# Vision tower of two layers: first mamba's E through TensorE, expert weights fetched ahead, merged class experts, pipelined norms

### Which function is being tuned?

```python
h = tok(x, W_proj, b_proj)                       # patches to tokens
h = h + mamba(layernorm(h))                      # "first mamba": cumulated sums of dB_u * E, over E + 1e-12
h = h + class_and_patch_experts(layernorm(h))    # 6 class tokens: 2 experts pairs each; 30 patch tokens: 1 MLP
h = h + towers(layernorm(h))                     # 24 layers of bidirectional mamba, then rms norm
h = h + routed_experts(layernorm(h))             # 8 experts, top 2, and one shared

# in the first mamba
dA_cumsum = exp(flip(cumsum(flip(dA_shift, 1), axis=1), 1))              # E
x_ss = cumsum(dB_u * dA_cumsum, axis=1) / (dA_cumsum + 1e-12)
y = einsum('bldn,bln->bld', x_ss, C) + xi * Dp
# class experts
for i in range(6):
    out = stack([gelu(tok_i @ A1_W[a] + A1_b[a]) @ A2_W[c] + A2_b[c] for a, c in PAIRS[i]])
    cls_outs.append(sum(out * gates(softmax(tok_i @ G_W[i]))))
# routed experts
routed = sum(comb[:, e] * (silu(x @ Wg[e].T) * (x @ Wu[e].T)) @ Wd[e].T for e in range(8))
out = routed + (silu(x @ sg.T) * (x @ su.T)) @ sd.T
```

### What does the change do?

The copy of E to PSUM goes from ScalarE to TensorE, as products with the identity. The norms get two sets of buffers; mean, subtraction and square of a block stand ahead of the previous block's end, and ScalarE loads one table set at the start. Weights of the class and patch experts are fetched in norm n1, those of the routed experts in norm nf, each tile with its own semaphore. Products of the class experts that share weights are merged into one with more columns. The routed experts' gate weights go to DRAM and come back by broadcast transfers into a double buffer.

```diff
 # first_mamba, ScalarE
-            def copy(b, n):
-                g = NST * b + n
-                act.wait_ge(s["E_done"], g + 1)
-                wait(act, s["X_done"], g - 1)
-                act.activation(E[:, n % 2, 0:WD], Es[:, fold(n), n % HELD, :], ACT.Copy).then_inc(s["copied"], 1)
...
 # first_mamba, TensorE
+            def hand_over(b, n):
+                g = NST * b + n
+                pe.wait_ge(s["E_done"], g + 1)
+                wait(pe, s["X_done"], g - 1)
+                for lo in range(0, WD, BANK):
+                    hi = min(lo + BANK, WD)
+                    last = pe.matmul(E[:, n % 2, lo:hi], B.ident[:], Es[:, fold(n), n % HELD, lo:hi],
+                                     start=True, stop=True)
+                last.then_inc(s["copied"], 1)
...
+            hand_over(0, 0)
             for b in range(NB):
                 for n in range(NST):
+                    if NST * b + n + 1 < NB * NST:
+                        hand_over(*divmod(NST * b + n + 1, NST))
                     here = [at for at in pieces(n, b) if at[0] in FIRST_PAIRED]
                     for at in here[:1]:
                         piece(*at)
...
 # normalise (before: one block after the other; sq, veps, lnv, rstd and the PSUM tile single)
+            if centre:
+                means(0)
+            for blk in range(NBLK):
+                if centre and blk + 1 < NBLK:
+                    means(blk + 1)
+                variances(blk)
...
+            act.preload_act_table_set(TABLES)
+            square(0)
+            for blk in range(NBLK):
+                if blk + 1 < NBLK:
+                    square(blk + 1)
                 act.wait_ge(var_done, done + blk + 1)
...
+            if centre:
+                subtract(0)
+            for blk in range(NBLK):
+                if centre and blk + 1 < NBLK:
+                    subtract(blk + 1)
+                finish(blk)
...
 # class_experts, TensorE, first layer; the second is merged in the same way, over the pairs that share w2
-                    for j, i in enumerate(members[x]):
-                        for k in range(ND):
-                            last = pe.matmul(ps1[:, number % 2, j * IMAGES:(j + 1) * IMAGES],
-                                             w1[:, x, k, m * 128:(m + 1) * 128], class_token(B.r, k, i),
-                                             start=(k == 0), stop=(k == ND - 1))
+                    for k in range(ND):
+                        last = pe.matmul(ps1[:, number % 2, 0:len(members[x]) * IMAGES]
+                                         .rearrange("p (j b) -> p j b", b=IMAGES),
+                                         w1[:, x, k, m * 128:(m + 1) * 128], class_tokens(B.r, k, members[x]),
+                                         start=(k == 0), stop=(k == ND - 1))
...
 # routed_experts
+            @block.sync
+            def _(sp):
+                sp.dma_start(kept, comb[:]).then_inc(s["comb_kept"], 16)
+                sp.wait_ge(s["comb_kept"], 16)
+                for b in range(NBLK):
+                    wait(sp, s["weighed"], (b - 1) * NEX * NF)
+                    src = kept[:, b * TB:(b + 1) * TB]
+                    sp.dma_start(cw[:, b % 2], src.unsqueeze(0).broadcast_to([128, NEX, TB])).then_inc(cw_in[b % 2], 16)
...
                 for b in range(NBLK):
-                    for e in range(NEX):
-
-                        wait(pe, s["cw_done"], TT + b * NEX + e)
-                        if e == 0 and b > 0:
-                            pe.wait_ge(s["hid_done"], b * STEPS)
-                        for hf in range(2):
-                            last = pe.matmul(gu[:, 0, hf, 0:HB], pick[:, e, :], comb[:, cols(b, hf)],
-                                             start=True, stop=True)
-                        last.then_inc(s["cw_full"], 1)
-                    pe.wait_ge(s["cw_done"], TT + (b + 1) * NEX)
...
 # build
+        with ExitStack() as held:
+            ew = ExpertWeights(nc, held, a)
+            normalise(nc, B, "n1", B.h, B.r, True, fetch=ew.fetch)
+            class_experts(nc, B, ew)
+            patch_expert(nc, B, ew)
         normalise(nc, B, "n2", B.h, B.r, True)
         towers(nc, B, stack("t_"), depth)
+        with ExitStack() as held:
+            rw = RoutedWeights(nc, held, a)
+            normalise(nc, B, "nf", B.r, None, False, a["nf"], B.h, fetch=rw.fetch)
+            normalise(nc, B, "n3", B.h, B.r, True)
+            routed_experts(nc, B, rw)
         store(nc, B, out)
```

More of the change, by code:

```diff
@@ L117, in _, with flat @@
                                       b[:, m:m + 1], None, ALU.add).then_inc(added, 1)
+def flat(tile):
+    if len(tile.shape) == 2:
+        return tile[:]
+    names = "abcd"[:len(tile.shape) - 1]
+    return tile[:].rearrange(f"p {' '.join(names)} -> p ({' '.join(names)})")
 def sharpen_root(dve, y, v, spare, done, before):
@@ L127, in sharpen_root, with normalise @@
     dve.wait_ge(done, before + 3)
-def normalise(nc, B, tag, src, dst, centre, weight_d=None, add_to=None):
+def normalise(nc, B, tag, src, dst, centre, weight_d=None, add_to=None, fetch=()):
     with ExitStack() as ctx:
         sb = lambda n, s, d=F32: ctx.enter_context(nc.sbuf_tensor(tag + n, s, d))
[L135 to L138, removed]
+        sq = sb("sq", [KD, 2, ND, TB])
+        veps = sb("veps", [KD, 2, TB])
+        lnv = sb("lnv", [KD, 2, TB])
+        rstd = sb("rstd", [KD, 2, TB])
         nw = sb("nw", [KD, ND])
-        ps = ctx.enter_context(nc.psum_tensor(tag + "ps", [128, 2, 2, BANK], F32))
-        mean, var = ps[0:KD, 0, :, 0:HB], ps[0:KD, 1, :, 0:HB]
+        ps = ctx.enter_context(nc.psum_tensor(tag + "ps", [128, 2, 2, 2, BANK], F32))
         w_in, mean_done, centred, squared, var_done, logged, rooted, refined, scaled = (
@@ L150, in normalise, with mean, var @@
         work = dst if centre else src
-        if weight_d is not None:
+        def mean(blk):
+            return ps[0:KD, 0, blk % 2, :, 0:HB]
+        def var(blk):
+            return ps[0:KD, 1, blk % 2, :, 0:HB]
+        if weight_d is not None or fetch:
             @block.sync
             def _(sp):
-                sp.dma_start(nw[:], weight_d).then_inc(w_in, 16)
-                sp.wait_ge(w_in, 16)
+                if weight_d is not None:
+                    sp.dma_start(nw[:], weight_d).then_inc(w_in, 16)
+                for tile, source, loaded in fetch:
+                    sp.dma_start(flat(tile), source).then_inc(loaded, 16)
+                if weight_d is not None:
+                    sp.wait_ge(w_in, 16)
@@ L158, in _, with means @@
         @block.tensor
         def _(pe):
-            for blk in range(NBLK):
-                if centre:
-                    wait(pe, centred, ND * (done_c + blk))
-                    for hf in range(2):
-                        for k in range(ND):
-                            last = pe.matmul(ps[0:KD, 0, hf, 0:HB], B.mean_w[:],
-                                             src[:, k, blk * TB + hf * HB:blk * TB + (hf + 1) * HB],
-                                             start=(k == 0), stop=(k == ND - 1))
-                    last.then_inc(mean_done, 1)
-                pe.wait_ge(squared, done + blk + 1)
-                wait(pe, logged, 2 * (done + blk))
+            def means(blk):
+                if blk >= 2:
+                    pe.wait_ge(centred, ND * (done_c + blk - 1))
@@ L171, in _ @@
                 for hf in range(2):
                     for k in range(ND):
-                        last = pe.matmul(ps[0:KD, 1, hf, 0:HB], B.mean_w[:], sq[:, k, hf * HB:(hf + 1) * HB],
+                        last = pe.matmul(ps[0:KD, 0, blk % 2, hf, 0:HB], B.mean_w[:],
+                                         src[:, k, blk * TB + hf * HB:blk * TB + (hf + 1) * HB],
                                          start=(k == 0), stop=(k == ND - 1))
-                last.then_inc(var_done, 1)
+                last.then_inc(mean_done, 1)
@@ new lines, in variances @@
+            def variances(blk):
+                pe.wait_ge(squared, done + blk + 1)
+                if blk >= 2:
+                    pe.wait_ge(logged, 2 * (done + blk - 2) + 1)
+                for hf in range(2):
+                    for k in range(ND):
+                        last = pe.matmul(ps[0:KD, 1, blk % 2, hf, 0:HB], B.mean_w[:],
+                                         sq[:, blk % 2, k, hf * HB:(hf + 1) * HB], start=(k == 0), stop=(k == ND - 1))
+                last.then_inc(var_done, 1)
@@ L177, in _, with square @@
+            if centre:
[4 more added lines that the diff above has]
+                variances(blk)
         @block.scalar
         def _(act):
-            for blk in range(NBLK):
+            def square(blk):
                 if centre:
                     act.wait_ge(centred, ND * (done_c + blk + 1))
-                wait(act, var_done, done + blk)
-                act.activation(sq[:], work[:, :, cols(blk)], ACT.Square).then_inc(squared, 1)
+                if blk >= 2:
```

(153 more changed lines are left out.)

54 lines of the change are left out of this document (21 added, 33 removed).

### Where does the old version spend its time?

The page is one execution under the profiler, slowest core; times in us unless marked ns, Lnnn a source line. Parts: engine busy times, 40 slices in busy tenths (PEclk is TensorE's granted clock), DMA queues, the critical chain, the costliest instruction groups (busy, mean ns, idle before and its releaser), DMA issues. The chain is left out here.

```text
span 19733.0 us, 188314 instructions
## 1 busy us (share of the span) xinstructions
PE 17533.9 (89%) x54582; PEld 9889.0 (50%) x54582; DVE 17496.0 (89%) x12183; ACT 12743.8 (65%) x25437; POOL 17596.1 (89%) x9862
## 2 busy tenths in 40 slices
PE   6679999999998998989999999999998989999979
PEld 3355545455554554545545455554554545555446
DVE  5649999999999999999999999999999999999932
ACT  6736666666666666666666666666666666666621
POOL 5539999999999999999999999999999999999910
PEclk7779999999999999999999999999999999999979
DMA  1113333333333333333333333333333333333310
GB/s 57 50 46 107 106 107 106 106 107 106 106 106 107 105 107 107 106 107 106 106 107 107 106 106 107 106 107 107 105 107 107 106 107 106 107 106 107 106 31 4
DMA packets 950637, 1930.80 MB, mean 98 GB/s; under 512 B 119772, under 2 KB 136296, under 8 KB 949064
## 3 DMA queue, kind: packets, MB, share of 16 engines
q1 hardware_dynamic: 949608, 1918.75, 35.0%
HBM read 1902.09 MB, written 16.22 MB: 97 GB/s over the span
## 5 line engine op out<-in xcount | busy, mean ns | idle before, releaser
L460 POOL TENSOR_TENSOR tw_W<-tw_dtu,tw_Bs 128x864 f32<-128x864 f32 x6144 | 12231.0, 2017 | 45.8 <-DVE tw_E L684 45.1
L752 PE MATMUL tw_y<-tw_G,ident 128*128 128x512 f32 (+1 forms) x24576 | 10317.6, 551 | 1404.1 <-DVE tw_G L696 802.3
L563 ACT ACTIVATE tw_E<-tw_dt,tw_A 128x288 f32<-128x288 f32 x17280 | 7756.3, 492 | 2901.4 <-DVE tw_G L696 2760.6
L684 DVE TENSOR_TENSOR_SCAN tw_E<-tw_E,tw_W 128x864 f32<-128x864 f32 x4224 | 8250.2, 1953 | 379.1 <-ACT tw_E L563 312.5
L752 PEld LDWEIGHTS tw_y<-tw_G,ident 128*128 128x128 f32 x24576 | 4574.7, 195 | 6247.4 <-issue 3539.4
L696 DVE TENSOR_TENSOR tw_G<-tw_E,tw_Cs 128x864 f32<-128x864 f32 x4224 | 4459.4, 1056 | 471.0 <-DVE tw_E L684 14.6
L469 POOL TENSOR_TENSOR tw_G<-tw_G,tw_Cs 128x864 f32<-128x864 f32 x1536 | 3095.6, 2015 | 359.5 <-DVE tw_G L682 353.8
L682 DVE TENSOR_TENSOR_SCAN tw_G<-tw_E,tw_W 128x864 f32<-128x864 f32 x1536 | 2990.4, 1947 | 48.8 <-ACT tw_E L563 48.2
L793 PE MATMUL tw_pairs<-tw_upad,tw_diag 128*128 128x288 f32 x9216 | 2475.3, 410 | 0.5 <-ACT tw_upad L606 0.5
L793 PEld LDWEIGHTS tw_pairs<-tw_upad,tw_diag 128*128 128x128 f32 x9216 | 1736.0, 189 | 666.9 <-ACT tw_upad L606 41.0
L620 ACT ACTIVATE tw_ucz<-tw_pairs,tw_vecs 128x288 f32<-128x288 f32 x1152 | 573.1, 498 | 1519.9 <-PE tw_pairs L793 1518.6
(11 more groups left out here) (236 smaller groups left out, 11199.5 us busy)
## 6 DMA issues: line engine op xcount, KB each, us to landing
tw_Bs<-tw_kept SPq DMA_DIRECT2D x3072, 288.0 KB, 4.4
tw_Cs<-tw_kept SPq DMA_DIRECT2D x3072, 288.0 KB, 3.6
fm_Bs<-fm_kept SPq DMA_DIRECT2D x64, 288.0 KB, 4.3
fm_Cs<-fm_kept SPq DMA_DIRECT2D x64, 288.0 KB, 3.6
tw_w_in<-in_t_w_in SPq DMA_DIRECT2D x24, 576.0 KB, 5.4
tw_kept<-tw_dbc SPq DMA_DIRECT2D x384, 36.0 KB, 2.6
em_x<-in_xT SPq DMA_DIRECT2D x4, 1728.0 KB, 8.2
tw_w_out<-in_t_w_out SPq DMA_DIRECT2D x24, 288.0 KB, 4.0
```

The source lines that it names most:

```text
L460: pool.tensor_tensor(W[:, n % RING, :].rearrange("p (c t) -> p c t", c=ND3), dtu[blk % 2][:, d, :].rearrange("p (c t) -> p c t", c=ND3), B ...
L563: last = act.activation(decay(n)[:, chunk(c)], dt[blk % 2][:, d, chunk(c)], ACT.Exp, scale=A[:, d, c, n % NST:n % NST + 1])
L684: dve.tensor_tensor_scan(h, h, w, 0.0, ALU.mult, ALU.add).then_inc(s["H_done"], 1)
L752: last = pe.matmul(y[:, lo:hi], B.ident[:], G[:, n % RING, lo:hi], start=False, stop=(n == STEPS - 1), skip_group_check=True)
```

### How long did it take before?

| | |
|---|---|
| median of 3 runs | 19738.95 us (19738.4 to 19740.52) |
| the profiled execution, its time | 19734.83 us |
| its span | 19733.0 us, mean granted clock 0.96 |
| busy TensorE / VectorE / ScalarE / GpSimd | 17533.9 / 17496.0 / 12743.8 / 17596.1 us |
| embedding and norm n0 | 0 to 126 us |
| first mamba | 126 to 860 us (its loop from 178 us) |
| norm n1 | 860 to 924 us |
| class experts, patch expert | 924 to 1165 us |
| norm n2, towers | 1165 to 18838 us |
| norms nf and n3 | 18838 to 18928 us |
| routed experts, store | 18928 to 19733 us |

### What was predicted before the run?

ScalarE was taken to bound the first mamba (busy 183.5 us of 200), with the towers, nine tenths of the time, untouched. Savings of 60 + 81 + 91 + 118 = 350 us gave 19389 us, range 19315 to 19445.

### Did it help?

The kernel now needs 1.7% less time.

| | before | after |
|---|---|---|
| median | 19739.74 us (4 runs, 19738.4 to 19744.76) | 19410.5 us (4 runs, 19406.74 to 19418.32) |
| profiled execution, its time | 19734.83 us | 19407.77 us |
| its span, mean granted clock | 19733.0 us, 0.96 | 19405.8 us, 0.974 |

The ratio is 0.9834 (95% interval 0.9822 to 0.9845): 329 us less. The two timelines, cut at the same instructions, say where 327 of them went; the rest is the difference between the profiled executions and the medians. The prediction's terms stand beside them.

A forecast was written before the change was run, and what follows sets the result against it.

The forecast's parts named there:

- Routed experts: Last stage: about 33 us of loading leaves VectorE's wait, spreads of 24 us a block mostly hidden by transfers; 118 us saved.
- Class experts: Before the patch expert: early loading saves 28 and 12 us, merged products (first layer halved, second a third less) 51; 91 us.
- Norms: n0, n1, n2 and the two last: pipelined rounds of about 9 us instead of 15.3, 21 us each and 18; 81 us.
- First mamba: First mamba, about 668 us: ScalarE bounds it; its E copies, at most 112 us, go to TensorE; 60 us saved after waits.
- the waits of its in-order stream: First mamba: waits of TensorE, which makes E in program order with its sums; allowed for in giving 60 us.
- The slower end that the forecast feared: First mamba: clock stays low, 8.6 us a state instead of 5.2, costing 430 us, 19880 us; slower given 0.03.

### Why was the prediction right in sum and wrong in the mamba?

The kernel went from 19739.74 to 19410.5 us; 19389 was forecast, with 19315 to 19445 as the range. The gain of 329 us comes from the stages around the mamba and the towers: waits for weights, idle rounds of the norms and small products. With the copy of E put back on ScalarE and all else changed, the kernel took 19419.48 us, so about 320 us are those stages' and 10 the mamba's. That the sum came within 21 us of the forecast is in part luck: the mamba gave 50 us less than forecast, the norms 28 more.

**Routed experts, forecast 118 us, measured 119.9.** The first wait of VectorE there fell from 48.84 to 15.93 us, since the weights had come during the last two norms, and the eight spreads of each block are gone. They were forecast at 3.0 us each, 24 a block, from one row. That held in the first block only (24.1 us); in the three others the first three took 1.98 us each and the last five 3.02, at half the clock, 21.0 us in all. The low clock also made the products behind them 2.4 us longer in each of these blocks, for which the forecast had no figure of its own; the two nearly cancel. Behind them TensorE's clock no longer falls: from 19000 to 19380 us it is granted 1.00 and busy in every microsecond. The first block still pays for the way over DRAM: VectorE has its gate weights at 18767.8 us, 12 us after the store was issued, and TensorE stood 5.2 us meanwhile.

**Class experts, forecast 91 us, measured 88.8.** The early weights shortened the stage's start by 24 us (28 forecast) and the wait ahead of the patch expert from 11 to 4 us (12 forecast). The merged products took 33 us where they took 62, and 19 where they took 47. The halving of the first layer was right, at a clock that stayed at 0.50. The second was forecast to lose a third and lost more than half: there the clock rose from 0.50 to full speed as well, which was not in the sum.

**Norms, forecast 81 us, measured 109.** The mechanism was right, the size too small. A round is 8.4 us and not 9, and the last block, which has no subtraction or square of a successor in its way, ends 4.3 us behind the third. In the norm ahead of the class experts that is 64.0 to 35.0 us; the 21 us of the forecast would have left 43, a full round for every block. The Trainium skill, "ScalarE: Activation LUTs", section on table sets, says that Ln followed by Exp needs a single table load when both come from the set that holds both. The trace agrees: one load of 1.28 us per norm stands where two per block stood in the first three norms.

**First mamba, forecast 60 us, measured 10.2.** This is the step that failed. It read "ScalarE bounds it: busy 183.5 us of 200", and took the removal of its 112 us of copies, less TensorE's load, as time. Its busy share was the highest, but it was not its amount of work that held the stage. In every block of 87 us ScalarE stood behind copies of projections that TensorE had not made yet, and the Ln and Exp whose result VectorE needs next stood behind those copies in its program. Two runs show it. With only these Ln and Exp put ahead of the copies, and the copy of E left where it was, the mamba fell from 699.9 to 668.8 us, three times what the change gave, while ScalarE did the same 604 us of work and was busier, 191 us of 200. And the same reordering of the changed kernel gave 667.9 us: once the order is right, it makes 1 us of difference which of the two engines copies E.

In the changed kernel the freed time turned into waiting: ScalarE's waits rose from 59 to 137 us, 117 of them for TensorE's projections, since TensorE now puts E among them and needs 5.33 us a state in the first states of a block. For VectorE, whose chain of operations spans the stage, the account closes. It waited 45 us less for E (60 to 14) and 15 less at the suffix scan, 60 us together. Against that it waited 25 us more for the reciprocal (53 to 78) and 13 more for the output projection. Its suffix scan also became slower by 1.7 us in each of seven blocks, 12 us, since it now started behind GpSimd's product of the same delta and not ahead of it. The forecast had put the cost of TensorE's load and "the waits of its in-order stream" at 52 of the 112 us; it did not have the wait in ScalarE's stream, nor the scan.

TensorE's amount of work was not the main bound. With 15 us of 200 taken from it (a part of the sums left out) the mamba stayed at 689.6 us: the blocks in which its clock held became 1.7 us shorter, the others, in which it fell to half at the block's start, became longer. With ScalarE's order mended the same cut gave 667.9 to 654.1 us, about 1.6 us a block and 4.5 at the start.

The Trainium skill, "Perfetto Trace Analysis", section "Identifying the Most-Contended Engine", takes the highest occupancy as the mark of the engine to improve first. Here occupancy named ScalarE, at 92%, and that was the right engine; but relieving it by 0.88 us a state gave 10 us, while the order of its program gave 31 us with no work removed. The next section of that page of the Trainium skill, "Optimization Strategy", advises to look into the gaps of that engine and at what ends them. The trace of the kernel before bears that out: 53 of ScalarE's 59 us of waits were for TensorE's projections.

The slower end that the forecast feared, a clock that stays low in the mamba and costs 430 us, did not come: TensorE's clock in the mamba rose from 0.77 to 0.96 of full speed as its load grew.

Open: how much of the mamba's 10 us would be left with the suffix scan at 1.96 us, since no run separates the meeting of scan and product from ScalarE's order in the changed kernel, and how much of the 14 us in the new order is load and how much is earlier sums. Of the other stages no single part was undone on the chip; their terms rest on the two traces.

### What carries over to other kernels?

Before a cost is moved off the busiest engine, list that engine's own waits: if it still waits while a consumer waits for it, the order of its program is the first thing to change, at no work. Put what a downstream engine needs next ahead of in-order copies of work for the next block. Weight transfers that nothing holds back belong one stage earlier; this gave 33 us of the 33 forecast in the routed experts, and 31 of 40 in the class and patch experts. Afterwards look at which instructions meet anew: here a scan that met another engine's product in a new order cost 12 us.

### What did the runs show of the hardware that was not expected?

In the mamba TensorE's granted clock was higher where it had more to do. From 350 to 550 us it was 0.79 with the copy on ScalarE (TensorE busy 129 us of 200), 0.96 with E on TensorE (171), and 0.92 with a part of the sums left out (156). Busy time alone does not tell it: with the copy on ScalarE and only the order of ScalarE's program changed, TensorE was busy 135 us of 200 both from 350 to 550 us, at 0.85, and from 550 to 750 us, at 0.78. In the class experts of the kernel before it was granted 0.50 (1.2 GHz) through 68 us of uninterrupted products, nearly all of 64 columns, and with the merged products of 128 and 192 columns still 0.50 through 30 us.

Of VectorE's suffix scan and GpSimd's product of the same delta, both 128x864, the one that started later took 3.6 to 3.8 us, and the other about 2. One block of the kernel before (scan first), then one of the kernel after (product first):

```profile
414.68 1.96 DVE L1263 TENSOR_TENSOR_SCAN fm_R<-fm_dt,fm_mask 128x864 f32<-128x864 f32 x1 [2.08 <-ACT fm_dt L1208]
414.72 3.72 POOL L1118 TENSOR_TENSOR fm_dtu<-fm_dt,fm_ucz 128x864 f32<-128x864 f32 x1 [4.03 <-ACT fm_dt L1208]
...
464.89 2.01 POOL L1158 TENSOR_TENSOR fm_dtu<-fm_dt,fm_ucz 128x864 f32<-128x864 f32 x1 [1.62 <-ACT fm_dt L1242]
465.08 3.63 DVE L1294 TENSOR_TENSOR_SCAN fm_R<-fm_dt,fm_mask 128x864 f32<-128x864 f32 x1
```

All eight blocks of both kernels show it. In the kernel before the scan came first in seven of them, in the kernel after in none.
